# Windowed attention block: values weighed straight into turned o, softmax sums applied ahead of the turn, mask on VectorE, shift on GpSimd

**Trace summary.** The page is one execution under the profiler, slowest core; times in us unless marked ns, Lnnn a source line. Parts: engine busy times, 40 slices in busy tenths (PEclk is TensorE's granted clock), DMA queues, the critical chain, the costliest instruction groups (busy, mean ns, idle before and its releaser), DMA issues.

```text
span 946.1 us, 36495 instructions
## 1 busy us (share of the span) xinstructions
PE 886.1 (94%) x15804; PEld 620.8 (66%) x15804; DVE 760.8 (80%) x1558; ACT 565.4 (60%) x1033; POOL 470.5 (50%) x440
## 2 busy tenths in 40 slices
PE   8776899999999999999999999999999999999985
PEld 5632467677666677776676767766667767767764
DVE  4465888898888898898798898898798898888542
ACT  3223557666656666765665765765666766765642
POOL 0146546636536636744735744753744653653400
PEclk9788999999999999999999999999999999999997
DMA  5101102201202201211210211210211210210100
GB/s 164 52 0 41 42 2 75 82 2 42 79 11 81 75 12 33 81 50 47 70 36 15 81 48 47 65 42 25 65 44 45 65 42 25 65 42 3 48 9 11
DMA packets 27327, 44.07 MB, mean 47 GB/s; under 512 B 4480, under 2 KB 15936, under 8 KB 27168
## 3 DMA queue, kind: packets, MB, share of 16 engines
q1 hardware_dynamic: 26480, 41.49, 15.5%
q10 hardware_dynamic: 688, 0.25, 0.1%
HBM read 18.84 MB, written 0.52 MB: 20 GB/s over the span
## 4 chain that ended last, share of the span: by engine, by line
PE 81%; issue 4%; DVE 4%; POOL 1%; ACT 1%; POOLq 0%; DVEq 0%
PE front L768 24%; PE front L775 9%; PE back L850 9%; PE weighed L826 8%; PE scores L795 7%; PE back L878 6%; PE front L807 5%; PE back L837 4%; PE back L930 3%; PE scores L784 2%; PE back L857 2%; PE back L871 1%; PE back L863 1%; POOL rope L1336 1%; DVE rope_b L1148 1%
## 5 line engine op out<-in xcount | busy, mean ns | idle before, releaser
L1328 POOL TENSOR_TENSOR rope<-rope,rope_b 128x512 f32<-128x512 f32 x192 | 242.4, 1273 | 160.8 <-DVE rope_b L1148 160.8
L768 PE MATMUL front<-wqkv,xk 128*128 128x512 f32 x576 | 298.1, 615 | 9.9 <-DVE rope_b L1148 8.3
L1336 POOL TENSOR_TENSOR rope<-rope,rnorm 128x512 f32<-128x512 f32 x192 | 196.4, 1045 | 44.9 <-DVE rnorm L1171 44.9
L995 ACT ACTIVATE sq<-front 128x512 f32<-128x512 f32 x192 | 114.9, 598 | 121.1 <-PE front L768 118.6
L1012 ACT COPY qk_t<-front 128x512 f32<-128x512 f32 x192 | 111.2, 592 | 97.4 <-PE front L775 97.4
L1144 DVE TENSOR_TENSOR rope<-front,rot 128x512 f32<-128x512 f32 x192 | 131.7, 686 | 44.6 <-ACT sq L995 38.4
L1125 DVE TENSOR_REDUCE ssq<-sq 128x8 f32<-128x512 f32 x192 | 127.8, 676 | 4.5 <-ACT sq L995 4.4
L1148 DVE TENSOR_TENSOR rope_b<-front,rot 128x512 f32<-128x512 f32 x192 | 130.5, 680 | 0.0
L768 PEld LDWEIGHTS front<-wqkv,xk 128*128 128x128 f32 x576 | 93.9, 193 | 54.2 <-issue 22.8
L775 PE MATMUL front<-ident,rope 128*128 128x128 f32 x768 | 114.1, 276 | 6.0 <-DVE rope_b L1148 5.2
L1349 POOL TENSOR_TENSOR rstd<-var,minus_half 128x2 f32<-128x2 f32 x24 | 17.0, 707 | 203.1 <-DVE var L1210 203.1
(11 more groups left out here) (213 smaller groups left out, 1308.6 us busy)
## 6 DMA issues: line engine op xcount, KB each, us to landing
v_late<-v SPq DMA_DIRECT2D x48, 390.0 KB, 3.8
wqkv<-in_wqkv SPq DMA_DIRECT2D x36, 256.0 KB, 2.8
v_late<-v SPq DMA_DIRECT2D x24, 130.0 KB, 3.6
wo<-in_wo SPq DMA_DIRECT2D x6, 512.0 KB, 4.0
w<-in_w SPq DMA_DIRECT2D x6, 341.0 KB, 3.0
w<-in_w SPq DMA_DIRECT2D x6, 192.0 KB, 2.6
qk_scale<-in_qk_scale SPq DMA_DIRECT2D x6, 128.0 KB, 4.3
o_t<-in_x_nb SPq DMA_DIRECT2D x2, 256.0 KB, 4.0
```

The source lines that it names most:

```text
L768: mm(bank[:, :], xk[:, b, t * P:(t + 1) * P], wqkv[:, c * CH:(c + 1) * CH], start=True, stop=True).then_inc(s_proj, 1)
L995: fn(sq[:, n % 4, :], bank_of("project", n)[:, :], ACT.Square).then_inc(s_sq, 1)
L1328: tt(ch, ch, rope_b[:, n % 4, :], ALU.add).then_inc(s_radd, 1)
L1336: tt(ch3, ch3, rnorm[:, t, c * HC:(c + 1) * HC].unsqueeze(2).broadcast_to([P, HC, DH]), ALU.mult).then_inc(s_rope, 1)
```

**Starting point.**

| | before |
|---|---|
| median of 3 runs | 948.35 us |
| the profiled execution, its span | 947.93 us, 946.1 us |
| TensorE matmul busy (PE) | 886.1 us, 94% |
| VectorE busy (DVE) | 760.8 us, 80% |
| ScalarE busy (ACT) | 565.4 us, 60% |
| GpSimd busy (POOL) | 470.5 us, 50% |
| DVE probs<-scores,negm (shift), 96 of 128x512 | 65.5 us, 683 ns each |
| DVE negm<-scores (lowest), 96 of 128x512 | 65.5 us, 682 ns each |
| DVE o<-weighed,rsum (evacuate), 96 of 128x512 | 66.4 us, 691 ns each |
| DVE rsum<-weighed (reciprocal), 96 of 128x8 | 19.4 us, 202 ns each |
| granted TensorE clock, mean | 0.981 |

**Reference program.**

```python
DEPTH = 6; HEADS = 16; DIM_HEAD = 64; WINDOW = 32; INNER = 1024; QK_SCALE = 8.0
for i in range(DEPTH):
    x = attn_layer(shift_tokens(x), Wqkv[i], q_scale[i], k_scale[i], Wo[i]) + x
    x = ffn_layer(shift_tokens(x), ...) + x

def attn_layer(x, Wqkv, qs, ksc, Wo):
    q, k, v = split heads of x @ Wqkv           # (b, 16, 256, 64)
    q, k = rotary(l2norm(q) * qs), rotary(l2norm(k) * ksc)
    return local_attention(q, k, v) @ Wo

def local_attention(q, k, v):                   # windows of 32; each looks at itself and the one before
    bq, bk, bv = windows of q, k, v
    bk2, bv2 = look(bk), look(bv)               # 64 keys for 32 queries
    mask = (it < jb) | (it > jb + w) | (jb == -1)
    sim = einsum('bhwie,bhwje->bhwij', bq, bk2) * QK_SCALE
    attn = softmax(where(mask, -max, sim), -1)
    return einsum('bhwij,bhwje->bhwie', attn, bv2)
```

**Modification.**

- TensorE writes no mask. VectorE adds an fp32 mask as it moves the scores from PSUM to SBUF (`add_mask`), takes the largest from SBUF (`lowest`), and GpSimd does the shift. The scores of every window take 64 keys; for the first window the mask is turned round.
- The sums of the softmax are taken by VectorE from the probabilities (`totals`), and GpSimd multiplies the probabilities by their reciprocals (`share`) before TensorE turns them.
- The weighing has the values as stationary operand (64 x 64) and the turned probabilities as moving operand (32 columns), so its output is already o turned. `turn_o` and `evacuate` are gone; ScalarE copies from the weighing's banks into `o_t`. The column of ones is gone.
- The lists of stages and the order of banks are new on every engine.

```diff
             def scores(s, half):
...
-                for par in range(2):
-                    mm(PS[par][:, :], identb[:, :], mask_q[:, :], start=True, stop=False, skip_group_check=True)
...
-                                end = (2 * j + side + 1) * KW
-                                last = mm(PS[par][32 * u:32 * u + 32, end - n:end],
-                                          qk_t[r:r + 64, 0, hh, w * WIN:(w + 1) * WIN], qk_t[r:r + 64, 1, hh, lo:lo + n],
-                                          start=False, stop=(j == GH - 1 and side == 1 and u == 3), skip_group_check=True)
+                                c = (2 * j + side) * KW
+                                last = mm(PS[par][32 * u:32 * u + 32, c:c + KW],
+                                          qk_t[r:r + 64, 0, hh, w * WIN:(w + 1) * WIN], qk_t[r:r + 64, 1, hh, lo:lo + KW],
+                                          start=True, stop=True, skip_group_check=True)
...
             def turn_probs(s, g):
...
-                pe.wait_ge(s_probs, at(4, s, g))
+                pe.wait_ge(s_share, at(NG, s, g))
...
-            def weigh(s, g):
+            def weigh(s, half):
...
                 for j in range(GH):
-                    h = 2 * (GH * half + j) + par
-                    for side in range(2):
-                        r = 64 * side
-                        for u in range(4):
-                            keys = (v_late, v)[u % 2][r:r + 64, batch(s) % 2, u // 2, h * VW:(h + 1) * VW]
-                            last = mm(PO[32 * u:32 * u + 32, side, j * VW:(j + 1) * VW],
-                                      probs_t[r:r + 64, g * GH + j, 32 * u:32 * u + 32], keys,
-                                      start=True, stop=True, skip_group_check=True)
+                    for u in range(4):
+                        for side in range(2):
+                            r = 64 * side
+                            late = u % 2 == 0 and (side, u) != (0, 0)
+                            c = j * P + u * WIN
+                            for par in range(2):
+                                h = 2 * (GH * half + j) + par
+                                values = (v_late if late else v)[r:r + 64, batch(s) % 2, u // 2, h * DH:(h + 1) * DH]
+                                last = mm(PO[64 * par:64 * par + 64, side, c:c + WIN], values,
+                                          probs_t[r:r + 64, (2 * half + par) * GH + j, 32 * u:32 * u + 32],
+                                          start=True, stop=True, skip_group_check=True)
...
-            def turn_o(s, n):
-                half, side = divmod(n, 2)
-                pe.wait_ge(s_o, at(NG, s, 2 * half + 1))
-                bank = free_bank("turn_o", n, s)
-                for j in range(4):
-                    c = half * 4 + j
-                    last = nc.tensor.transpose(bank[:, j * P:(j + 1) * P], o[:, side, c * P:(c + 1) * P], ident[:, :])
-                last.then_inc(s_oturn, 1)
...
             def keep_o(s, n):
                 half, side = divmod(n, 2)
-                act.wait_ge(s_oturn, at(4, s, n))
+                act.wait_ge(s_av, at(2, s, half))
...
                 nc.scalar.copy(tokens_of(o_t[:, half * 4:half * 4 + 4, :], side),
-                               bank_of("turn_o", n)[:, :].rearrange("p (j t c) -> p j t c", j=4, t=NT)).then_inc(s_ot, 1)
+                               PO[:, side, :].rearrange("p (j t c) -> p j t c", j=4, t=NT)).then_inc(s_ot, 1)
...
+            def add_mask(s, k):
                 half, par = divmod(k, 2)
                 dve.wait_ge(s_scores, at(2, s, half))
...
+                tt(probs_of(k), blocks(PS[par]), mask[:, :, :].unsqueeze(1).broadcast_to([P, GH, 2, KW]),
+                   ALU.add).then_inc(s_masked, 1)
+
+            def lowest(s, k):
+                dve.wait_ge(s_masked, at(4, s, k))
+                nc.vector.tensor_reduce(negm[:, k, :, :], probs_of(k), AX.X, ALU.max, negate=True).then_inc(s_negm, 1)
+
+            def totals(s, k):
+                dve.wait_ge(s_probs, at(NG, s, k))
+                nc.vector.tensor_reduce(total[:, k, :, :], probs_of(k), AX.X, ALU.add).then_inc(s_total, 1)
+                dve.wait_ge(s_total, at(NG, s, k))
+                nc.vector.reciprocal(rsum[:, k, :, :], total[:, k, :, :]).then_inc(s_rsum, 1)
...
+            def shift(s, k):
+                pool.wait_ge(s_negm, at(4, s, k))
+                pr = probs_of(k)
+                tt(pr, pr, negm[:, k, :, :].unsqueeze(3).broadcast_to([P, GH, 2, KW]), ALU.add).then_inc(s_shifted, 1)
+
+            def share(s, k):
+                pool.wait_ge(s_rsum, at(NG, s, k))
+                pr = probs_of(k)
+                tt(pr, pr, rsum[:, k, :, :].unsqueeze(3).broadcast_to([P, GH, 2, KW]), ALU.mult).then_inc(s_share, 1)
```

More of the change, by code:

```diff
@@ L8 @@
 F32 = mybir.dt.float32
-BF16 = mybir.dt.bfloat16
 ALU = mybir.AluOpType
@@ L28 @@
 GH = HEADS // NG
-VW = DH + 1
 NCOL = 8
@@ L40, in build @@
     with ctx:
-        ctx.enter_context(nc.allow_low_precision(reason="the mask added to the scores is bf16"))
         def sb(name, shape, dt=F32):
@@ L58, in build @@
         ident = sb("ident", [P, P])
-        identb = sb("identb", [P, P], BF16)
         mean_w = sb("mean_w", [P, P])
@@ L63, in build @@
         rot = sb("rot", [P, 2, NT, 4 * DH])
-        mask_q = sb("mask_q", [P, CH], BF16)
+        mask = sb("mask", [P, 2, KW])
         minus_half = sb("minus_half", [P, 8])
@@ L77, in build @@
         rnorm = sb("rnorm", [P, NT, 2 * HEADS])
-        v = sb("v", [P, 2, NT, HEADS * VW])
-        v_late = sb("v_late", [P, 2, NT, HEADS * VW])
+        v = sb("v", [P, 2, NT, INNER])
+        v_late = sb("v_late", [P, 2, NT, INNER])
         qk_t = sb("qk_t", [P, 2, 8, N])
@@ L84, in build @@
         probs_t = sb("probs_t", [P, HEADS, P])
-        rsum = sb("rsum", [P, 2, NG, GH])
-        o = sb("o", [P, 2, INNER])
+        total = sb("total", [P, NG, GH, 2])
+        rsum = sb("rsum", [P, NG, GH, 2])
+        entry_w = sb("entry_w", [P, 10, P])
         o_t = sb("o_t", [P, 8, N])
@@ L124, in build @@
         s_negm = sem("negm_ready")
+        s_masked = sem("scores_masked")
         s_shifted = sem("scores_shifted")
@@ L129, in build @@
         s_av = sem("values_weighted")
+        s_total = sem("totals_ready")
         s_rsum = sem("rsum_ready")
-        s_o = sem("o_ready")
-        s_oturn = sem("o_turned")
+        s_share = sem("shares_ready")
         s_ot = sem("o_t_ready")
@@ L193, in window @@
             return 4 * (u // 2) + 2 * side + u % 2
[L195 to L205, removed]
+        USES = [("out", 0, 3, 6), ("turn", 1, 1, 0), ("project", 0, 0, 1), ("project", 1, 0, 0),
+                ("turn", 2, 1, 1), ("turn_probs", 0, 2, 7), ("turn", 3, 1, 0), ("project", 2, 0, 1),
+                ("project", 3, 0, 0), ("center", 0, 3, 6), ("scores", 0, 1, 2), ("turn", 4, 1, 1),
+                ("turn", 5, 1, 0), ("turn_probs", 1, 2, 7), ("turn", 6, 1, 1), ("project", 4, 0, 0),
+                ("project", 5, 0, 1), ("weigh", 0, 2, 4), ("turn_probs", 2, 2, 6), ("turn_probs", 3, 2, 7),
+                ("turn", 7, 1, 0), ("final", 0, 4, 0), ("project", 6, 0, 1), ("gates", 0, 3, 6),
+                ("project", 7, 0, 0), ("third", 0, 3, 7), ("weigh", 1, 2, 4), ("project", 8, 0, 1),
+                ("values", 0, 3, 6), ("scores", 1, 1, 2), ("project", 9, 0, 0), ("project", 10, 0, 1),
+                ("contract", 0, 3, 7), ("project", 11, 0, 0), ("turn", 0, 0, 1)]
         LAST_LAG = 4
@@ L242, in build @@
         soft_t = probs_t[:, :, :].rearrange("p h q -> p (h q)").rearrange("p (b n) -> p b n", n=2 * N)
-        w_e = [o[:, 0, i * P:(i + 1) * P] for i in range(8)]
+        w_e = [entry_w[:, i, :] for i in range(8)]
         WQ, WK, WV, WOT, XQ, XK, XV, SAME = range(8)
-        vb1, vb2 = o[:, 1, 0:P], o[:, 1, P:2 * P]
+        vb1, vb2 = entry_w[:, 8, :], entry_w[:, 9, :]
         ctx_t, x_nb = flat(o_t)[:, 0:T], flat(o_t)[:, T:2 * T]
@@ L292, in entry_loads @@
             load(ident[:, :], a["ident"], e_xq)
-            load(identb[:, :], a["identb"], s_const)
-            load(mask_q[:, :], a["mask_q"], s_const)
+            load(mask[:, :, :], a["mask"], s_const)
             load(rot_base[:, :, :], a["rot_base"], s_const)
@@ L303, in entry_more_loads @@
             load(w_e[XK][0:DC, :], a["xwk"], e_ctx)
-        C_LOADS = 3 * 16
+        C_LOADS = 2 * 16
         def entry_tensor(pe):
@@ L628, in entry_gpsimd @@
             pool.wait_ge(e_kept, 2 * B)
-        ZEROED = 4
+        ZEROED = 2
         block = ctx.enter_context(nc.Block())
@@ L704, in step @@
                 go(next_out, i, 3)
-                go(late_values, i, 1)
+                go(late_values, i, 0)
                 go(next_feed, i, 3)
@@ L733, in free_bank @@
                 elif user == "scores":
-                    pe.wait_ge(s_shifted, at(4, p, 2 * j + 1))
+                    pe.wait_ge(s_masked, at(4, p, 2 * j + 1))
                 elif user == "turn_probs":
@@ L737, in free_bank @@
```

(263 more changed lines are left out.)

15 lines of the change are left out of this document (removed).

**Outcome.** The edit cost 4.0% of the run time.

The changed kernel takes 983.24 us (median of 4 runs, 982.25 to 987.7), the kernel before 947.01 us beside it: ratio 1.0402, interval 1.0367 to 1.0436. It is 36 us slower, where 921 us and a range of 885 to 968 us had been forecast.

A forecast was written before the change was run, and what follows sets the result against it. The prediction took TensorE to bound the steady part: 948 us, less 63 for work taken off it, plus 28 for the slower weighing and 8 for new waits, gave 921 us, between 885 and 968 us.

The forecast's parts named there:

- TensorE bounds the steady part.: Steady part: TensorE busy 195.9 of 200 us at full clock, VectorE 176.2, GpSimd 106.9; waits chain almost wholly through TensorE.
- The mask products and the turns of o save 63 us.: Work removed from TensorE: mask products 25 us in 24 passes, turns of o about 38 us, together 63 us.
- The weighing with 64 stationary and 32 moving columns costs 17 ns an instruction, 28 us more in all.: Weighing on TensorE, 256 instructions a pass: from 12 ns each, 76 us, to 17 ns, 104 us; 28 us of loss.
- VectorE stays level.: VectorE's work: mask and totals replace shift and evacuation, so its load stays level.
- 8 us for new waits.: Three engines over 80% busy, two more GpSimd hops in each softmax: 8 us allowed, mostly for VectorE's and GpSimd's order.
- The way named for a slower kernel: Stationary loads of 64 columns at 23 ns or more, TensorE waiting about 1.2 us a pass for GpSimd's probabilities: 978 us.
- its first inference: Whole kernel: waits run almost wholly through TensorE, so work taken off it shortens the time until another engine takes over.

**Why the prediction was wrong.**

The forecast was 921 us; the kernel took 983 us. The main cause of the measured outcome is a load that comes too late, and no term of the forecast stood for it. The change puts one copy, that of a pass's late values, ahead of the loads of the next layer's projection weights in SyncE's list, the queue in which DMAs are asked for, where it had stood behind them (its lag went from 1 to 0, that of the loads stayed 1). The copy waits for the pass's last projection, so the first of six loads went out 4.5 to 5.4 us ahead of the product that uses it, where it had gone out 28.5 to 29.9 us ahead before. At each of five layer starts TensorE stood still for 5.6 to 6.8 us (31 us in the trace). In the first of them it stopped at 181.8 us, the granted clock fell to 0.50, one of its two levels, 1.2 GHz, at 184.6, the products went on at 188.6, and the clock was back at 191.4. Moving those loads one step forward, with nothing else changed, took the changed kernel from 983.2 to 943.0 us, 40 us. Putting the copy ahead of the loads in the old kernel, with nothing else changed, took that from 946.6 to 999.3 us. The Trainium skill's page "TensorE: Matmul & The Clock Gate" (Part 1: The HAM clock gate) says that the throttled state is the default and activity releases it; the trace agrees, with a half clock of 6.8 us around each of the five waits and a granted clock of 1.00 in the same stretches once the loads are early.

Point by point:

- **"TensorE bounds the steady part."** Mostly right. In ordinary steps after the change it is busy 32.7 of 33.7 us. But the forecast took every microsecond of TensorE's work at its full price. With the loads early and the mask products put back, 0.86 us a pass or 21 us in all, the kernel took 8.7 us more.
- **"The mask products and the turns of o save 63 us."** Right as work: 1.05 and 1.75 us of start-to-start distance a pass, 67 us in 24 passes.
- **"The weighing with 64 stationary and 32 moving columns costs 17 ns an instruction, 28 us more in all."** Right in size. Undisturbed, 128 instructions of it take 2.00 us to the start of what follows, 15.6 ns each, against 0.79 us for 64 before, 12.3 ns. With the stops inside it, it takes 4.69 us a pass against 3.66, 25 us more. The working had a slip: it divided 0.37 us by four products and took 92 ns as the pace of the loads of 128 columns, but the loads of those products start 111 ns apart. Here is the Trainium skill beside it: "TensorE: Matmul & The Clock Gate" (LDWEIGHTS) says that the time to load the stationary operand scales with its number of columns. The trace agrees in direction: with twice the columns the profile's mean for a load went from 105 to 136 ns, and the instructions became slower though their moving columns halved. The experiments don't part this from the number of array tiles at work, which fell from eight to four.
- **"VectorE stays level."** The exchange of stages was level (mask, largest and totals 214.5 us, where largest, shift and evacuation took 216.8), but VectorE's busy time rose by 32 us, 760.8 to 792.9. The inverse norm's small operations now begin while GpSimd is at work and end only when one of its operations does: two that took 195 and 187 ns take 1.2 us each, 49 us more in all, of which the norm's later operations give back 4.
- **"8 us for new waits."** Too small, and the smaller miss. With the loads early a steady step, from the first projection of one pass to that of the next, took 33.86 us against 34.93, so 1.07 us less, where 2.80 us went off TensorE and 1.03 us came back with the weighing. The missing 0.7 us a step, 17 us in 24 passes, lie in the distances from other stages to what follows them: projections 0.35, spread and variance 0.22, contract 0.07, turns of q and k 0.08 us more. VectorE's share of the chain of waits, 4% before, is 12% in the changed kernel with early loads; its longer norm may be behind part of the 0.7 us, but no run takes that away alone.
- **The ends.** No term either. With early loads the first four intervals between passes took 128.3 us instead of 121.2, and from the last pass's first projection to the end it took 116.8 us instead of 106.5. The 19 steady intervals between them gave back 19 us, and the ends took 17 of them. So the rest of the change was worth 3.6 us by the medians, and not 27. Why the ends grew stays open.
- **The way named for a slower kernel.** It reached 978 us, and that this is near the measured 983 is luck, as its causes did not occur: weighing at 23 ns an instruction (15.6 undisturbed) and late probabilities from GpSimd. Leaving out the multiplication by the reciprocals on GpSimd, 100 us of work and a hop in each softmax, gave 6.5 us.

The step of the forecast that failed is therefore its first inference, that work taken off TensorE shortens the time until another engine takes over, so that what the change adds and removes on the engines is all there is to count. Its only term for waits was 8 us, put mostly to VectorE's and GpSimd's order. The runs showed in its place a wait for loads worth 40 us, from one line of SyncE's list: the copy of the late values went from behind the loads to ahead of them. The loads depend on products of the same pass, and their issue had been spread over 28.9 us, one load as each part of the buffer came free; behind the copy all six went out within 3.1 us.

**What to carry to other kernels.**

When stages move between steps of a software pipeline, lay the list of the DMA queue beside the compute lists and ask for each load which product frees its buffer, which one wants it, and what stands between in the queue. An in-order queue with one wait ahead of a load (here for the last values of a pass) ties that load to something it does not need. A wait that shows as "issue" a few times, always at the same kind of boundary and with DMA busy beside it, points to a late load: look at the time of its issue before any engine is blamed. And a pipeline's ends have a price of their own: one microsecond off each of 19 steps was here almost eaten by ten more at the end and seven at the start.

**What the runs showed of the hardware.**

Small VectorE operations of 128x64 that start while GpSimd works end when a GpSimd operation does. Two groups after (busy us, mean ns, idle us):

```profile
L1128 DVE TENSOR_SCALAR ssq_c<-ssq 128x64 f32<-128x64 f32 x24 | 29.2, 1216 | 0.8
L1129 DVE TENSOR_SCALAR minus_half_ssq<-ssq 128x64 f32<-128x64 f32 x24 | 29.0, 1209 | 0.0
```

and one place in the timeline of both engines:

```profile
530.68 1.25 DVE L1128 TENSOR_SCALAR ssq_c<-ssq 128x64 f32<-128x64 f32 x1
531.85 1.30 DVE L1129 TENSOR_SCALAR minus_half_ssq<-ssq 128x64 f32<-128x64 f32 x1
533.19 0.20 DVE L1135 TENSOR_SCALAR rnorm<-ssq_c 128x64 int32<-128x64 int32 x1
...
529.37 3.73 POOL L1294 TENSOR_TENSOR rope<-rope,rope_b 128x512 f32<-128x512 f32 x3
```

GpSimd works from 529.37 to 533.10 us, and VectorE's operations of 128x64 end with its second and third sum, at 531.9 and 533.15 us; the one after takes 0.20 us. After the change GpSimd was busy at all 24 starts of these two, and all 48 ended within 0.16 us of the end of one of its operations; before, it was idle at all 24, and they took 195 and 187 ns. The reduction of 128x512 took 668 ns after and 676 ns before and did not suffer. The Trainium skill's page "SBUF — State Buffer" (SBUF: two separate sides) says that VectorE and GpSimd share one pair of ports, locked for a whole instruction, which VectorE wants for a fast mode or for two SBUF inputs; the trace agrees, with 1.0 us more for each operation held up.

By this trace TensorE also waits for its own instructions. A long run of small products stops about once in a step, for no engine's sake: in the changed kernel with early loads the second half of the weighing stopped after 113 to 118 of 128 instructions for 0.4 to 1.0 us, and one half of the scores after 106 to 111, 0.63 and 0.48 us a step on the mean of 16 steps. Two rows of the timeline and one of the page of that kernel (the instruction queue's packets, MB and share):

```profile
175.99 1.30 PE L783 MATMUL scores<-qk_t 64*32 64x64 f32 x107
177.81 0.42 PE L783 MATMUL scores<-qk_t 64*32 64x64 f32 x21 [0.52 <-issue]
...
q8 instruction: 122, 2.00, 0.9%
```

The queue moves 122 packets of 16,384 bytes for 31,228 instructions of TensorE, 256 for each packet. The trace has 46 stops of over 0.15 us inside the scores and the weighing, and all 46 end 1.2 to 1.6 us after such a packet has landed (here 176.45 and 177.81 us); packets come 7 us apart on the mean, so some 6% would fall there by chance. The stops lie 251 to 255, 996 to 1,004 or, once, 1,257 of TensorE's instructions apart. In the kernel before, 18 of 19 such stops end in the same 1.2 to 1.6 us, and so do the two longest of the old kernel with late loads, 2.3 and 3.0 us. The kernel before had fewer and longer ones, 13 in 16 steps with 0.92 us a step in all, so at most 0.2 us of a step's difference are theirs. Why a packet is late at one place and not at another stays open.
